# The query's bias as a product on TensorE, and its two parts read from PSUM by ScalarE and VectorE

## Chip, cores and metric

One core of a Trainium2 chip runs the whole program. The metric is the time of one execution on the device in microseconds. TensorE is called PE, VectorE DVE, ScalarE ACT, GpSimd POOL and SyncE SP in the rows; PEld is PE's loading of weights, SPq the queue from which SP issues its DMAs.

## The reference

x is 8 x 1024 x 512, the context 8 x 64 x 512, in float32. There are 16 heads of 32 columns.

```
def _L0_xattn_ref(query, key, value, Wq, bq, Wk, bk, Wv, bv, Wo, bo):
    q = query @ Wq.T + bq
    k = key @ Wk.T + bk
    v = value @ Wv.T + bv
    ...
    scores = jnp.einsum('bqhd,bkhd->bhqk', q, k) / np.sqrt(HEAD_DIM).astype(np.float32)
    probs = jax.nn.softmax(scores, axis=-1)
    out = jnp.einsum('bhqk,bkhd->bqhd', probs, v)
    ...
    return out @ Wo.T + bo
def _L0_ffn_ref(x, w_freq_real, w_freq_imag, bias):
    x_freq = jnp.fft.fft(x, axis=-1)
    y_freq = jnp.einsum('bnd,do->bno', x_freq, w)
    y = jnp.real(jnp.fft.ifft(y_freq, axis=-1))
    return y + bias
x = x + _L0_xattn_ref(_layernorm(x, axis=-1), ctx_1024, ctx_1024, ...)
x = x + _L0_ffn_ref(_layernorm(x, axis=-1), ...)
```

## The kernel before

The 8192 rows of x are cut into 64 tiles of 128 rows (8 per batch). A setup turns and scales the weights, makes keys and values of the context, and folds the Fourier transforms with the complex weights into one real matrix of 512 x 512, called ffn. Then the tiles go through the pipeline.

Every float32 operand of a product is split into two float16 parts, high and low, where low is what high leaves over. A product then takes three passes (high by high, high by low, low by high). A product over 512 columns of input is C = 4 pieces by 3 passes, so 12 matmuls into one bank of PSUM. Left operands are needed turned, which DMA transposes issued by SP do (n1T, qT, probT, oT, n2T).

The order is written out by hand. Each engine has its list of stages with a lag, `staged((lag, stage), ...)`. In step k an engine runs each stage of its list, in the order of the list, on tile k - lag. So the scores (lag 1) of step k are those of tile k-1, and the queries (lag -2) those of tile k+2. Engines don't share a step counter; they meet by semaphores, and `due` puts the waits ahead of an instruction. An engine executes what it has in its written order.

The lists in step k are:

- PE (L1088 on): scores of k-1, queries of k+2, values of k-3, project of k-5, forward of k-7.
- DVE: stat1 of k+6, result of k-8, maximum and shift of k-1, reciprocals of k-3, take_q of k+2, take_o of k-3, o_rest of k-4, residual of k-5, moments1 of k+6, p_rest of k-1, stat2 and moments2 of k-5.
- ACT: first_norm of k+5, place_keys (every fourth step), exponentials and p_high of k-1, n1_high of k+5, second_norm and n2_high of k-6, o_high of k-3, q_high of k+2.
- POOL: n2_rest of k-7, n1_rest of k+4, deviation2 of k-6 (three small instructions), add_bo of k+2, q_rest of k+1, add_bias of k-7, deviation1 of k+6 (three small ones).
- SP: load or store, then the transposes of o (k-4), n1 (k+4), q (k+1), n2 (k-6) and prob (k-1).

The way of a query tile before: PE's `queries` (L1040) leaves 12 products in ps_q. DVE's `take_q` (L799) scales them and adds the bias, which bq_rows holds in every row, into q_sum in SBUF. This frees ps_q for the next tile. ACT's `q_high` rounds q_sum to float16 into q_parts (a call of the helper at L474), POOL's `q_rest` subtracts that from q_sum for the low part (the helper at L383), and SP turns q_parts into qT, which the scores use.

The softmax of a tile: DVE's `maximum` (L805) and `shift` (L811) read the scores in ps_s and write shifted; ACT's `exponentials` (L575) makes prob and `p_high` (L581) its high part; DVE's `p_rest` (L839) makes the low part.

Of the kernel before, what the change touches and what calls it, by code (L numbers as in the profile page):

```python
# [27 lines left out]
P = 128  # L28
# [20 lines left out]
def xattn_ffn_kernel(nc, x, ctx, Wq, bq, Wk, bk, Wv, bv, Wo, bo, w_real, w_imag, bias, cos_sin, identity, out):  # L49
# [21 lines left out]
    with stack:  # L71
# [16 lines left out]
        bq_rows = sb("bq_rows", [P, D], F32)  # L88
        bo_rows = sb("bo_rows", [P, D], F32)
# [44 lines left out]
        q_sum = sb("q_sum", [P, 2, D], F32)  # L134
# [35 lines left out]
        q_made, q_kept, q_hi, q_lo = map(sem, ("q_made", "q_kept", "q_hi", "q_lo"))  # L170
        keys_placed = sem("keys_placed")
# [80 lines left out]
        def _(sp):  # L252
# [27 lines left out]
            sp.dma_start(bv_rows[:], bv.partition_broadcast(P)).then_inc(bv_in, 16)  # L280
            sp.dma_start(bo_rows[:], bo.partition_broadcast(P)).then_inc(rows_in, 16)
# [40 lines left out]
            def load(b, t):  # L322

                if t % TG == 0:
                    group = t // TG
                    if t == 0 and isinstance(b, int):
                        sp.wait_ge(cols_lo, 8)
                        sp.wait_ge(kv_lo, 1)
# [43 lines left out]
        def _(pool):  # L372
# [7 lines left out]
            pool.wait_ge(ones_set, 2)  # L380

# [62 lines left out]
            def q_rest(b, t):  # L444
                due(pool, (q_hi, at(b, t) + 1), alone=True)
                parts_of = q_parts[:, t % 2].rearrange("p g u a d -> p a u g d")
                rest(parts_of[:, LOW], q_sum[:, t % 2].rearrange("p (u g d) -> p u g d", u=2, d=HD),
                     parts_of[:, HIGH]).then_inc(q_lo, 1)

            step = staged((7, n2_rest), (-4, n1_rest), (6, deviation2), (-2, add_bo), (-1, q_rest), (7, add_bias),  # L450
# [19 lines left out]
        def _(act):  # L470
# [112 lines left out]
            def q_high(b, t):  # L583

                due(act, (q_kept, at(b, t) + 1))
                due(act, (q_turned[t % 2], rounds(b, t) * 16))
                if t == 0 and isinstance(b, int):
                    act.wait_ge(a_made, C)
                    act.wait_ge(a_sum, 2 * C)
                high(q_parts[:, t % 2, :, :, HIGH].rearrange("p g u d -> p u g d"),  # L590
                     q_sum[:, t % 2].rearrange("p (u g d) -> p u g d", u=2, d=HD)).then_inc(q_hi, 1)
# [10 lines left out]
            def o_high(b, t):  # L602
# [4 lines left out]
            step = staged((-5, first_norm), (-1, place_keys), (1, exponentials), (1, p_high), (-5, n1_high), (6, second_norm),  # L607
                          (6, n2_high), (3, o_high), (-2, q_high))
# [53 lines left out]
        def _(dve):  # L662
# [92 lines left out]
            def query_factors():  # L755
# [8 lines left out]
                dve.tensor_scalar(bq_rows[:], bq_rows[:], gains[:, 1, PB:PB + 1], None, ALU.mult).then_inc(query_ready, 1)  # L764
# [27 lines left out]
            def take_q(b, t):  # L792
# [140 lines left out]
        def _(pe):  # L933
# [98 lines left out]
            def queries(b, t):  # L1032
                if t == 0 and isinstance(b, int):
                    pe.wait_ge(weight_turned, 16)
                    pe.wait_ge(a_sum, 2)
# [96 lines left out]
```

## Time and profile before

| | us |
|---|---|
| median of 3 runs | 755.85 |
| lowest and highest of the 3 | 755.44, 758.63 |
| the profiled execution | 755.07 |
| its span, first to last instruction | 753.3 |

| engine | busy us | share of the span |
|---|---|---|
| PE | 674.3 | 90% |
| DVE | 617.7 | 82% |
| POOL | 608.0 | 81% |
| ACT | 431.2 | 57% |

Busy is the time in which an engine executes something; waits are not in it. The shares hold for the whole span, setup and drain included. In a timeline row the first number is the start, the second how long it lasts, and a bracket at the end gives the idle time ahead of it with what ended it. The end shown for a DVE or ACT instruction can lie some 0.08 us behind the start of the next one, since the two overlap.

### The profile page before, as it was taken

The numbers are of one execution on the slowest core, as the hardware profiler recorded it, in microseconds if no ns is written. First come the engines' busy times: TensorE is split into PE (matmuls) and PEld (weight loads), VectorE is DVE, ScalarE is ACT, GpSimd is POOL, SyncE is SP. The second block draws the span as 40 slices with busy tenths as digits, with TensorE's granted clock in tenths as the row PEclk, the third lists the DMA queues.
The fourth block names the chain that finished last, engine by engine and source line by source line (L and its number), as shares of the span: only waits on it lengthen the run. The fifth ranks groups of instructions, "written<-read, shape, count | busy, mean of one in ns | idle before, by whom it ended". The sixth has DMA issues, their size and how long they took to land.

```text
span 753.3 us, 18810 instructions
## 1 busy us (share of the span) xinstructions
PE 674.3 (90%) x6332; PEld 361.0 (48%) x6332; DVE 617.7 (82%) x930; ACT 431.2 (57%) x581; POOL 608.0 (81%) x729
## 2 busy tenths in 40 slices
PE   5899766898989999999999999999999999999886
PEld 4788533444445444444444444444444444455432
DVE  2688659999998988888888888888888988889952
ACT  3453565656666665656566656565666666555521
POOL 3145788799998999999999999899989999995553
PEclk9999998999999999999999999999999999999998
DMA  9463599999999999999999999999999999999982
GB/s 274 176 167 114 105 173 174 194 185 215 217 202 219 211 211 213 210 214 216 215 209 214 207 205 213 209 211 218 213 212 208 203 210 217 185 199 190 176 168 84
DMA packets 427908, 147.91 MB, mean 196 GB/s; under 512 B 413792, under 2 KB 415456, under 8 KB 427744
## 3 DMA queue, kind: packets, MB, share of 16 engines
q1 hardware_dynamic: 427872, 147.44, 97.7%
q8 instruction: 21, 0.34, 0.2%
q14 instruction: 15, 0.12, 0.0%
HBM read 26.28 MB, written 16.78 MB: 57 GB/s over the span
## 4 chain that ended last, share of the span: by engine, by line
POOL 32%; PE 26%; issue 15%; DVE 11%; DMA 10%; ACT 3%; SPq 2%; POOLq 1%; DVEq 0%; ACTq 0%
POOL q_parts L383 8%; POOL n_parts L383 7%; PE ps_ffn L1076 7%; PE ps_proj L1065 7%; DMA n2T<-n_parts 7%; POOL rows L430 6%; PE ps_q L1040 6%; POOL rstd L405 4%; POOL vareps L402 2%; DVE most L805 2%; DMA oT<-o_parts 2%; PE ps_o L1053 2%; POOL rows L442 2%; PE ps_s L1027 1%; DVE shifted L811 1%
## 5 line engine op out<-in xcount | busy, mean ns | idle before, releaser
L1076 PE MATMUL ps_ffn<-ffn,n2T 128*128 128x512 f16 x768 | 178.4, 382 | 34.1 <-DMA n2T<-n_parts 33.2
L1040 PE MATMUL ps_q<-WqT,n1T 128*128 128x512 f16 x768 | 181.6, 387 | 2.4 <-DVE q_sum L799 2.4
L1065 PE MATMUL ps_proj<-WoT,oT 128*128 128x512 f16 x768 | 176.3, 379 | 8.2 <-DMA oT<-o_parts 8.2
L383 POOL TENSOR_TENSOR n_parts<-n,n_parts 128x512 f16<-128x512 f32 x128 | 149.7, 1187 | 16.9 <-ACT n_parts L474 15.8
L1076 PEld LDWEIGHTS ps_ffn<-ffn,n2T 128*128 128x128 f16 x768 | 71.1, 98 | 139.7 <-DMA n2T<-n_parts 48.0
L549 ACT ACTIVATE n<-rows,minus_mean,rstd 128x512 f32 (+1 forms) x64 | 52.0, 813 | 148.7 <-POOL minus_mean L415 148.6
L575 ACT ACTIVATE prob<-shifted,factors 128x1024 f32<-128x1024 f32 x64 | 73.4, 1148 | 85.9 <-DVE shifted L811 85.9
L383 POOL TENSOR_TENSOR q_parts<-q_sum,q_parts 128x512 f16<-128x512 f32 x64 | 119.0, 1860 | 0.0
L1040 PEld LDWEIGHTS ps_q<-WqT,n1T 128*128 128x128 f16 x768 | 71.1, 99 | 85.5 <-issue 9.6
L1065 PEld LDWEIGHTS ps_proj<-WoT,oT 128*128 128x128 f16 x768 | 70.6, 98 | 85.3 <-DMA oT<-o_parts 6.3
L839 DVE SCALAR_TENSOR_TENSOR prob_parts<-prob,prob_parts 128x1024 f16<-128x1024 f32 x64 | 89.3, 1395 | 3.0 <-ACT prob_parts L581 2.9
L405 POOL TENSOR_TENSOR rstd<-vareps,minus_half 128x1 f32<-128x1 f32 x128 | 72.4, 566 | 18.3 <-POOL vareps L402 3.1
L430 POOL TENSOR_TENSOR rows<-rows,bias_rows 128x512 f32 (+1 forms) x64 | 85.8, 1341 | 0.0
L789 DVE SCALAR_TENSOR_TENSOR rows<-ps_ffn,factors,rows 128x512 f32 (+1 forms) x64 | 47.8, 747 | 46.2 <-POOL rows L430 32.2
L474 ACT ACTIVATE n_parts<-n 128x512 f16<-128x512 f32 x128 | 79.6, 622 | 6.8 <-DMA n1T<-n_parts 4.1
L442 POOL TENSOR_TENSOR rows<-rows,bo_rows 128x512 f32 (+1 forms) x64 | 81.0, 1266 | 0.1
L811 DVE TENSOR_TENSOR shifted<-ps_s,most 128x1024 f32<-128x1024 f32 x64 | 78.4, 1225 | 2.7
L805 DVE TENSOR_REDUCE most<-ps_s 128x16 f32<-128x1024 f32 x64 | 77.7, 1214 | 2.6 <-PE ps_s L1027 2.6
L851 DVE SCALAR_TENSOR_TENSOR rows<-ps_proj,factors,rows 128x512 f32 (+1 forms) x64 | 48.0, 750 | 26.6 <-PE ps_proj L1065 26.3
L581 ACT ACTIVATE prob_parts<-prob 128x1024 f16<-128x1024 f32 x64 | 67.6, 1057 | 3.0
L415 POOL TENSOR_SCALAR minus_mean<-moments,rstd 128x1 f32<-128x1 f32 x128 | 47.3, 370 | 19.6 <-POOL rstd L405 16.4
L1053 PEld LDWEIGHTS ps_o<-value_blocks,probT 128*128 128x128 f16 x1536 | 55.0, 97 | 14.6 <-DMA probT<-prob_parts 0.3
(132 smaller groups left out, 841.3 us busy)
## 6 DMA issues: line engine op xcount, KB each, us to landing
rows<-in_x_dram SPq DMA_DIRECT2D x32, 512.0 KB, 4.3
out_dram<-rows SPq DMA_DIRECT2D x32, 512.0 KB, 3.6
key_stack<-ffn SPq DMA_DIRECT2D x12, 128.0 KB, 2.7
raw<-in_ctx_dram SPq DMA_DIRECT2D x1, 1024.0 KB, 6.2
raw<-in_L_xattn_Wk_dram SPq DMA_DIRECT2D x4, 256.0 KB, 7.6
raw<-in_L_xattn_Wv_dram SPq DMA_DIRECT2D x1, 1024.0 KB, 10.4
wide<-cos_sin_dram SPq DMA_DIRECT2D x1, 1024.0 KB, 12.6
raw<-n_L_ffn_w_freq_real_dram SPq DMA_DIRECT2D x2, 512.0 KB, 9.4
```

Source lines behind the costliest of these rows:

```text
L383: return pool.tensor_tensor(to, whole, high, ALU.subtract)
L405: pool.tensor_tensor(rstd[:, norm, slot], vareps[:, norm, slot], minus_half[:], ALU.pow).then_inc(done, 1)
L430: pool.tensor_tensor(row, row, bias_rows[:], ALU.add).then_inc(x2b_made, 1)
L442: pool.tensor_tensor(row, row, bo_rows[:], ALU.add).then_inc(xb_made, 1)
L474: return act.activation(to, whole, ACT.Copy)
L575: act.activation(prob[:], shifted[:].rearrange("p h n -> p (h n)"), ACT.Exp, scale=factors[:, SCORES:SCORES + 1]).then_inc(p_made, 1)
L805: dve.tensor_reduce(most[:, t % 2], scores, AX.X, ALU.max).then_inc(s_max, 1)
L811: dve.tensor_tensor(shifted[:], scores, most[:, t % 2].unsqueeze(2).to_broadcast([P, HEADS, KEYS]), ALU.subtract).then_inc(s_shifted, 1)
L839: dve.scalar_tensor_tensor(out=prob_parts[:, t % 2, LOW], in0=prob[:], scalar=2.0 ** P_GAIN, in1=prob_parts[:, t % 2, HIGH], op0=ALU.mult, ...
L1040: last = pe.matmul(ps_q[:], n1T[:, t % 2, left, c], WqT[:, right, :, c, :], start=(c == 0 and i == 0), stop=(c == C - 1 and i == 2))
L1065: last = pe.matmul(ps_proj[:], oT[:, t % 2, left, c], WoT[:, right, :, c, :], start=(c == 0 and i == 0), stop=(c == C - 1 and i == 2))
L1076: last = pe.matmul(ps_ffn[:], n2T[:, t % 2, left, c], ffn[:, right, c], start=(c == 0 and i == 0), stop=(c == C - 1 and i == 2))
```

## The change

The bias of the queries is added by PE. Row 0 and row 64 of a matrix pick_rows are ones and the rest zeros. bq_parts holds the scaled bias rounded to fp32r in its upper 64 rows and what the rounding left over in its lower 64. One product of the two, ahead of the twelve, puts the bias into ps_q. ACT's q_high then reads ps_q itself and scales it. `q_rest` is now a stage of DVE, in the place of take_q in DVE's list: it reads ps_q and the high part and writes the low one. POOL has no part in the queries any more. q_sum is gone. On ACT the stage q_high moves from the end of its list to the place behind p_high. The columns of Wq and bq are laid out on the host by halves, so that ps_q has the order of q_parts.

```diff
@@ -278,6 +280,7 @@
             sp.dma_start(bv_rows[:], bv.partition_broadcast(P)).then_inc(bv_in, 16)
+            sp.wait_ge(rows_picked, 1)
             sp.dma_start(bo_rows[:], bo.partition_broadcast(P)).then_inc(rows_in, 16)
@@ -325,6 +328,7 @@
                         sp.wait_ge(cols_lo, 8)
+                        sp.wait_ge(part_lo, 2)
                         sp.wait_ge(kv_lo, 1)
@@ -378,6 +382,12 @@
             pool.wait_ge(ones_set, 2)
+            pool.memset(bo_rows[:, :P], 0.0).then_inc(ones_row, 1)
+            pool.wait_ge(ones_row, 1)
+            for head in range(2):
+                pool.memset(bo_rows[head * KEYS:head * KEYS + 1, :P], 1.0).then_inc(ones_row, 1)
+            pool.wait_ge(ones_row, 3)
+            pool.tensor_copy(pick_rows[:], bo_rows[:, :P]).then_inc(rows_picked, 1)
@@ -441,13 +451,7 @@
-            def q_rest(b, t):
-                due(pool, (q_hi, at(b, t) + 1), alone=True)
-                parts_of = q_parts[:, t % 2].rearrange("p g u a d -> p a u g d")
-                rest(parts_of[:, LOW], q_sum[:, t % 2].rearrange("p (u g d) -> p u g d", u=2, d=HD),
-                     parts_of[:, HIGH]).then_inc(q_lo, 1)
-
-            step = staged((7, n2_rest), (-4, n1_rest), (6, deviation2), (-2, add_bo), (-1, q_rest), (7, add_bias),
+            step = staged((7, n2_rest), (-4, n1_rest), (6, deviation2), (-2, add_bo), (7, add_bias),
                           (-6, deviation1))
@@ -582,13 +586,14 @@
             def q_high(b, t):
 
-                due(act, (q_kept, at(b, t) + 1))
+                due(act, (q_made, at(b, t) + 1))
                 due(act, (q_turned[t % 2], rounds(b, t) * 16))
...
-                high(q_parts[:, t % 2, :, :, HIGH].rearrange("p g u d -> p u g d"),
-                     q_sum[:, t % 2].rearrange("p (u g d) -> p u g d", u=2, d=HD)).then_inc(q_hi, 1)
+                act.activation(q_parts[:, t % 2, :, :, HIGH].rearrange("p g u d -> p (g u) d"),
+                               ps_q[:].rearrange("p (h d) -> p h d", d=HD), ACT.Identity, bias=0.0,
+                               scale=factors[:, QUERY:QUERY + 1]).then_inc(q_hi, 1)
@@ -604,8 +609,8 @@
-            step = staged((-5, first_norm), (-1, place_keys), (1, exponentials), (1, p_high), (-5, n1_high), (6, second_norm),
-                          (6, n2_high), (3, o_high), (-2, q_high))
+            step = staged((-5, first_norm), (-1, place_keys), (1, exponentials), (1, p_high), (-2, q_high), (-5, n1_high), (6, second_norm),
+                          (6, n2_high), (3, o_high))
@@ -761,7 +766,10 @@
-                dve.tensor_scalar(bq_rows[:], bq_rows[:], gains[:, 1, PB:PB + 1], None, ALU.mult).then_inc(query_ready, 1)
+                link(dve.tensor_scalar(bq_rows[:], bq_rows[:], gains[:, 1, PQ:PQ + 1], 2.0 ** LN_GAIN, ALU.mult, ALU.mult))
+                link(dve.tensor_copy(bq_parts[:], bq_rows[:]))
+                low = slice(P // 2, P)
+                dve.tensor_tensor(bq_parts[low], bq_rows[low], bq_parts[low].bitcast(F32), ALU.subtract).then_inc(query_ready, 1)
@@ -789,15 +797,16 @@
-            def take_q(b, t):
+            def q_rest(b, t):
...
-                due(dve, (q_made, at(b, t) + 1))
-                due(dve, (q_lo, at(b, t) - 1))
-                dve.scalar_tensor_tensor(out=q_sum[:, t % 2], in0=ps_q[:], scalar=factors[:, QUERY:QUERY + 1], in1=bq_rows[:],
-                                         op0=ALU.mult, op1=ALU.add).then_inc(q_kept, 1)
+                due(dve, (q_hi, at(b, t) + 1))
+                parts_of = q_parts[:, t % 2].rearrange("p g u a d -> p a (g u) d")
+                dve.scalar_tensor_tensor(out=parts_of[:, LOW], in0=ps_q[:].rearrange("p (h d) -> p h d", d=HD),
+                                         scalar=factors[:, QUERY:QUERY + 1], in1=parts_of[:, HIGH],
+                                         op0=ALU.mult, op1=ALU.subtract).then_inc(q_lo, 1)
@@ -1031,14 +1040,17 @@
                 if t == 0 and isinstance(b, int):
+                    pe.wait_ge(rows_picked, 1)
+                    pe.wait_ge(query_ready, 3)
...
-                due(pe, (q_kept, at(b, t)))
+                due(pe, (q_lo, at(b, t)))
+                pe.matmul(ps_q[:], pick_rows[:], bq_parts[:], start=True, stop=False)
                 for c in range(C):
                     for i, (left, right) in enumerate(PASSES):
                         last = pe.matmul(ps_q[:], n1T[:, t % 2, left, c], WqT[:, right, :, c, :],
-                                         start=(c == 0 and i == 0), stop=(c == C - 1 and i == 2))
+                                         start=False, stop=(c == C - 1 and i == 2))
                 last.then_inc(q_made, 1)
```

What this does to the queues, for one step of the loop. A row gives the line, the instruction and the semaphores that it waits for. First ACT, from exponentials to o_high; before:

```order
L575 ACTIVATE prob<-shifted,factors 128x1024 [waits p_lo,s_shifted]
L581 ACTIVATE prob_parts<-prob 128x1024 [waits p_turned_1,p_made]
L474 ACTIVATE n_parts<-n 128x512 [waits n1_turned_1,n1_made]
L555 ISA [waits n2_lo,x2_shift]
L555 ACTIVATE n<-rows,minus_mean,rstd 128x512
L474 ACTIVATE n_parts<-n 128x512 [waits n2_turned_0,n2_made]
L474 ACTIVATE o_parts<-o_rows 128x512 [waits o_turned_1,o_kept]
L474 ACTIVATE q_parts<-q_sum 128x2x8x32 [waits q_turned_0,q_kept]
```

The same step of ACT after the change:

```order
L579 ACTIVATE prob<-shifted,factors 128x1024 [waits p_lo,s_shifted]
L585 ACTIVATE prob_parts<-prob 128x1024 [waits p_turned_1,p_made]
L594 ACTIVATE q_parts<-ps_q,factors 128x16x32 [waits q_turned_0,q_made]
L478 ACTIVATE n_parts<-n 128x512 [waits n1_turned_1,n1_made]
L559 ISA [waits n2_lo,x2_shift]
L559 ACTIVATE n<-rows,minus_mean,rstd 128x512
L478 ACTIVATE n_parts<-n 128x512 [waits n2_turned_0,n2_made]
L478 ACTIVATE o_parts<-o_rows 128x512 [waits o_turned_1,o_kept]
```

q_parts moved from the end of the step to the place behind prob_parts, and waits for PE's q_made in place of q_kept of DVE. Next DVE, from maximum to p_rest; before:

```order
L805 TENSOR_REDUCE most<-ps_s 128x16 [waits s_made]
L811 TENSOR_TENSOR shifted<-ps_s,most 128x1024 [waits p_made,s_max]
L825 RECIPROCAL per_sum<-ps_o 128x16 [waits o_made]
L799 SCALAR_TENSOR_TENSOR q_sum<-ps_q,factors,bq_rows 128x512 [waits q_lo,q_made]
L831 TENSOR_TENSOR o_rows<-ps_o,per_sum 128x512 [waits o_lo,o_rec]
L672 TENSOR_TENSOR o_parts<-o_rows,o_parts 128x512 [waits o_hi]
L851 ISA [waits xb_made,proj_made]
L851 SCALAR_TENSOR_TENSOR rows<-ps_proj,factors,rows 128x512
```

After the change:

```order
L814 TENSOR_REDUCE most<-ps_s 128x16 [waits s_made]
L820 TENSOR_TENSOR shifted<-ps_s,most 128x1024 [waits p_made,s_max]
L834 RECIPROCAL per_sum<-ps_o 128x16 [waits o_made]
L807 SCALAR_TENSOR_TENSOR q_parts<-ps_q,factors,q_parts 128x16x32 [waits q_hi]
L840 TENSOR_TENSOR o_rows<-ps_o,per_sum 128x512 [waits o_lo,o_rec]
L677 TENSOR_TENSOR o_parts<-o_rows,o_parts 128x512 [waits o_hi]
L860 ISA [waits xb_made,proj_made]
L860 SCALAR_TENSOR_TENSOR rows<-ps_proj,factors,rows 128x512
```

The place in the row is the same; the instruction writes q_parts, and its wait is now for q_hi, which ACT's q_parts raises. Last POOL, one step from add_bo to n1_rest; before:

```order
L442 TENSOR_TENSOR rows<-rows,bo_rows 128x512
L383 TENSOR_TENSOR q_parts<-q_sum,q_parts 128x2x8x32 [waits q_hi]
L430 ISA [waits n2_made]
L430 TENSOR_TENSOR rows<-rows,bias_rows 128x512
L193 REGISTER_ALU
```

After:

```order
L452 TENSOR_TENSOR rows<-rows,bo_rows 128x512
L440 ISA [waits n2_made]
L440 TENSOR_TENSOR rows<-rows,bias_rows 128x512
L195 REGISTER_ALU
L412 TENSOR_SCALAR vareps<-moments 128x1 [waits x_moments]
```

q_parts has left POOL's row, and the bias add follows the bo add at once.

## Rows read from the trace of the kernel before

**Rows 1.** The page: busy time by engine; the chain that ended last, by engine.
```profile
PE 674.3 (90%) x6332; PEld 361.0 (48%) x6332; DVE 617.7 (82%) x930; ACT 431.2 (57%) x581; POOL 608.0 (81%) x729
...
POOL 32%; PE 26%; issue 15%; DVE 11%; DMA 10%; ACT 3%; SPq 2%; POOLq 1%; DVEq 0%; ACTq 0%
```

**Rows 2.** The chain inside 400 to 424 us: start us, us, what.
```profile
411.34 2.14 POOL q_parts L383
...
421.31 2.14 POOL q_parts L383
```

**Rows 3.** Busy us of the engines in a stretch: from:to, us, each engine; clock, DMA.
```profile
350.00:450.00 100.00, 94.05 (x923) 46.12 (x921) 86.32 (x131) 61.76 (x84) 91.29 (x112) 1.00 1.05 211
```

**Rows 4.** Timeline, VectorE, first steps and tile 61: start us, us, engine, line.
```profile
102.36 1.23 DVE L811 TENSOR_TENSOR shifted<-ps_s,most 128x1024 f32<-128x1024 f32 x1
...
113.61 2.34 DVE L701 SCALAR_TENSOR_TENSOR ffn<-wide,gains,ffn 128x2048 f16<-128x2048 f32 x1
...
147.92 1.22 DVE L811 TENSOR_TENSOR shifted<-ps_s,most 128x1024 f32<-128x1024 f32 x1
...
691.95 1.22 DVE L811 TENSOR_TENSOR shifted<-ps_s,most 128x1024 f32<-128x1024 f32 x1
```

**Rows 5.** Timeline, VectorE, ScalarE and POOL in the steady stretch, one step.
```profile
406.86 1.23 DVE L811 TENSOR_TENSOR shifted<-ps_s,most 128x1024 f32<-128x1024 f32 x1
...
408.12 1.15 ACT L575 ACTIVATE prob<-shifted,factors 128x1024 f32<-128x1024 f32 x1 [0.93 <-DVE shifted L811]
408.17 0.66 DVE L799 SCALAR_TENSOR_TENSOR q_sum<-ps_q,factors,bq_rows 128x512 f32<-128x512 f32 x1
...
408.74 0.68 DVE L831 TENSOR_TENSOR o_rows<-ps_o,per_sum 128x512 f32<-128x512 f32 x1
...
409.34 0.68 DVE L672 TENSOR_TENSOR o_parts<-o_rows,o_parts 128x512 f16<-128x512 f32 x1
409.38 1.06 ACT L581 ACTIVATE prob_parts<-prob 128x1024 f16<-128x1024 f32 x1
...
410.35 0.61 ACT L474 ACTIVATE n_parts<-n 128x512 f16<-128x512 f32 x1
410.45 0.75 DVE L851 SCALAR_TENSOR_TENSOR rows<-ps_proj,factors,rows 128x512 f32 x1 [0.43 <-PE ps_proj L1065]
...
411.21 1.26 DVE L839 SCALAR_TENSOR_TENSOR prob_parts<-prob,prob_parts 128x1024 f16<-128x1024 f32 x1
...
412.39 0.68 DVE L856 BATCH_NORM_STATS2 stats<-rows 128x6 f32 x1
...
413.54 0.69 DVE L817 BATCH_NORM_STATS2 stats<-rows 128x6 f32 x1 [0.18 <-issue]
...
414.92 0.75 DVE L789 SCALAR_TENSOR_TENSOR rows<-ps_ffn,factors,rows 128x512 f32 x1 [0.68 <-POOL rows L430]
...
415.58 1.22 DVE L805 TENSOR_REDUCE most<-ps_s 128x16 f32<-128x1024 f32 x1
...
420.09 1.26 POOL L442 TENSOR_TENSOR rows<-rows,bo_rows 128x512 f32 x1
...
420.94 1.50 DVE L839 SCALAR_TENSOR_TENSOR prob_parts<-prob,prob_parts 128x1024 f16<-128x1024 f32 x1
```

**Rows 6.** Groups by line: xcount, busy us, mean ns, idle before.
```profile
L956 PE MATMUL ps_q<-turned 128*128 128x512 f32 x24 | 5.9, 394 | 0.0
...
L517 ACT ACTIVATE keys<-ps_q,bk_cols 128x512 f32<-128x512 f32 x2 | 1.4, 690 | 1.5 <-PE ps_q L956 1.5
```

**Rows 7.** DMA issues by name: count and median us from issue to landing.
```profile
qT<-q_parts SPq DMA_TRANSPOSE x64, 3.3
```

**Rows 8.** Timeline, PE while the pipeline fills.
```profile
119.08 1.04 PE L1027 MATMUL ps_s<-batch_keys,qT 64*128 64x64 f16 x32 [4.64 <-DVE shifted L811]
...
120.06 4.65 PE L1040 MATMUL ps_q<-WqT,n1T 128*128 128x512 f16 x12
...
132.43 2.75 PE L1065 MATMUL ps_proj<-WoT,oT 128*128 128x512 f16 x12 [2.50 <-DMA oT<-o_parts]
```

More of the change, by code:

```diff
@@ L88, in xattn_ffn_kernel @@
         bq_rows = sb("bq_rows", [P, D], F32)
+        bq_parts = sb("bq_parts", [P, D], F32R)
+        pick_rows = sb("pick_rows", [P, P], F32R)
         bo_rows = sb("bo_rows", [P, D], F32)
@@ L133, in xattn_ffn_kernel @@
         n2T = sb("n2T", [P, 2, 2, C, P], F16)
-        q_sum = sb("q_sum", [P, 2, D], F32)
+        sb("room_of_the_setup", [P, 2, D], F32)
         q_parts = sb("q_parts", [P, 2, PAIRS, 2, 2, HD], F16)
@@ L169, in xattn_ffn_kernel @@
             sem, ("x_stats", "x_moments", "x_var_eps", "x_rstd", "x_shift", "n1_made", "n1_hi", "n1_lo"))
-        q_made, q_kept, q_hi, q_lo = map(sem, ("q_made", "q_kept", "q_hi", "q_lo"))
-        keys_placed = sem("keys_placed")
+        q_made, q_hi, q_lo = map(sem, ("q_made", "q_hi", "q_lo"))
+        keys_placed, rows_picked, ones_row = map(sem, ("keys_placed", "rows_picked", "ones_row"))
         s_made, s_max, s_shifted, p_made, p_hi, p_lo = map(
@@ L860, in moments2 @@
                 dve.bn_aggr(moments[:, 1, t % 4], stats[:, 1, t % 2]).then_inc(x2_moments, 1)
-            step = staged((-6, stat1), (8, result), (1, maximum), (1, shift), (3, reciprocals), (-2, take_q),
+            step = staged((-6, stat1), (8, result), (1, maximum), (1, shift), (3, reciprocals), (-2, q_rest),
                           (3, take_o), (4, o_rest), (5, residual), (-6, moments1), (1, p_rest), (5, stat2),
@@ L1119, in given @@
         args.append(nc.dram_tensor(name, a.shape, _mybir.dt.from_np(a.dtype), kind="ExternalInput").ap())
+    by_half = _np.arange(inputs["L0_xattn_bq"].size).reshape(2, 8, -1).transpose(1, 0, 2).ravel()
     for name in _INS:
-        given(f"in_{name}_dram", _np.ascontiguousarray(inputs[name]))
+        laid = inputs[name][by_half] if name in ("L0_xattn_Wq", "L0_xattn_bq") else inputs[name]
+        given(f"in_{name}_dram", _np.ascontiguousarray(laid))
     width = inputs["x"].shape[-1]
```

## The prediction, made before the changed kernel was run

> **What bounds the kernel now.** The page comes first: PE is busy 90% of the span, DVE 82%, POOL 81%, and the chain that ended last lies on POOL for 32% and on PE for 26% [rows 1]. Shares of a whole span don't say which engine sets the pace, so the next view is the chain inside one steady stretch. There it is a run of POOL instructions, one behind the other: q_parts, rows, the small rstd work, n_parts, rows, q_parts again, with 9.97 us from one q_parts to the next (411.34 to 421.31) [rows 2]. The stretch from 350 to 450 us holds 100/9.9 = 10.1 such steps; PE is busy 94.05 us of it, so 9.3 us a step, with the clock at its full 2.4 GHz level (1.00) [rows 3]. So POOL's queue sets the step, PE is 0.6 us behind it, and DVE, busy 86.32 us or 8.5 us a step, has about 1.3 us of air. From the first VectorE "shifted" (tile 0, 102.36) to that of tile 6 (147.92) there are 6 steps of the filling pipeline, 45.6 us. From tile 6 to tile 61 (691.95) there are 55 steps in 544.0 us, 9.89 us each [rows 4].
>
> **What the change takes away.** POOL's q_parts, 2.14 us a step in the steady stretch [rows 2]. POOL's own round becomes 9.97 - 2.14 = 7.8 us, and POOL stops being the bound. On VectorE take_q (0.66 us at 408.17 [rows 5]) is replaced by q_rest, which also reads PSUM once and SBUF once over 512 elements: no change in work, 0.66 us again. On ScalarE q_high is one ACTIVATE in place of another. Its source becomes PSUM and its scale a column of SBUF. Bounds are 0.61 us (the n_parts row at 410.35 [rows 5]) and 0.69 us (ps_q with a bias column, L517 [rows 6]); I take 0.65.
>
> **What it adds on PE.** One product of 128x512 in fp32r ahead of the twelve. The 24 key products into ps_q have this shape and type and took 5.9 us busy, 0.25 us each [rows 6]. PE's step becomes 9.3 + 0.25 = 9.6 us. The memsets and the copy of POOL, and the copy and the subtraction of the bias on VectorE, stand once in the setup. VectorE's part is two instructions over 512 elements, at 0.66 to 0.69 us each [rows 5] some 1.3 us, most of it inside a wait for ScalarE's parts; the load of x now waits for part_lo too, which is there before cols_lo. I put the setup at +2 us, with the second reason below, between 0 and +5.
>
> **What it moves, and the wait that this makes.** This is the term that decides. VectorE's q_rest of tile k+2 stands where take_q stood: behind maximum, shift and the reciprocals, ahead of take_o. take_q waited for PE alone. q_rest waits for q_hi, so for ScalarE's q_high of the same tile. And q_high stands in ScalarE's program directly behind exponentials and p_high of tile k-1, and exponentials waits for the shift that VectorE has just finished. Both queues run in their written order (the rows of the order above). So in every step VectorE ends shift, and then stands idle until ScalarE has gone through exponentials, p_high and q_high; queued behind the waiting q_rest are take_o, o_rest, residual, moments1, p_rest, both statistics, result, maximum, and the next shift. Nothing can run past it. Before, VectorE filled exactly this time with 3.1 us of work: from 408.09, the end of shift, to p_rest at 411.21 [rows 5].
>
> That is a closed round, and its length is a sum of rows [rows 5]:
> From shift to q_rest: 0.03 to the start of exponentials (408.09 to 408.12), 1.26 to p_high (409.38), 0.97 to the next ACTIVATE (410.35), 0.65 for q_high, 0.03 for the hand-over back (taken as that of shift to exponentials): 2.94 us.
> From q_rest to the end of the next shift, start to start where the next instruction followed at once: q_rest 0.66 (as q_sum), take_o 0.60 (408.74 to 409.34), o_rest 0.68, residual and moments1 0.76 (410.45 to 411.21), p_rest 1.18 (to 412.39), stat2, moments2 and the issue time behind them 1.15 (to 413.54), stat1 0.69, result 0.66 (414.92 to 415.58), maximum 1.22, shift 1.23: 8.83 us. Where I took a whole duration because the next one waited here (q_sum's, o_rest, stat1), about 0.26 us must go again, since an instruction that doesn't wait begins some 0.08 us before the end shown for the one ahead of it (408.74 against 408.17 + 0.66).
> Together 2.94 + 8.83 - 0.26 = 11.5 us a step. The low end is 11.2: p_high as close behind exponentials as their 1.15 us allow, no issue time ahead of stat1, q_high at 0.61. The high end is 11.85: p_rest takes 1.50 instead of 1.26 when it meets a POOL instruction, as at 420.94 [rows 5], q_high takes 0.69, and 0.05 stands for the hand-over back.
>
> Do the others hold 11.5? Count from the end of shift. PE takes 9.6 us; its queries wait for q_lo at about +3.7, which releases ps_q, and its scores for the next tile are then done some 6 us before maximum wants them. POOL takes 7.8. The transposed q of tile k+1 starts about +8 and lands 3.3 us later [rows 7], at +11; ScalarE wants it (q_turned, for q_high of tile k+3) at +13.7. So VectorE and ScalarE alone set the step.
>
> **The sum.** Steady: 55 x (11.5 - 9.89) = +88.5 us. The filling steps: the same round without the stages that don't run yet. Without result, residual, stat2, moments2, take_o and o_rest it is 8.1 us (step 1 and 2, the second with the 2.3 us of the ffn split [rows 4]), then 8.7, 9.3, and twice 10.85: 58.2 against 45.6, +12.6 us. Ahead of tile 0's shift, q_high of tile 2 waits for the transposed q of tile 0 as before, but now VectorE waits with it: within the +2. The drain from tile 61 on has no q in it: 0, at most 3 us less. In all 88.5 + 12.6 + 2 = +103 us. The profiled execution took 755.07 us (span 753.3, 1.8 around it) and so becomes 858.2; the median of the three runs lies 0.8 higher, which gives 859. I take 858.5.
>
> **A rule beside it.** p_rest and POOL's q_parts overlap in the steady stretch: q_parts took 2.14 us at 411.34, and p_rest 1.50 at 420.94, where it began before POOL's rows add (420.09 + 1.26) had ended [rows 2, 5]. The Trainium skill, "SBUF — State Buffer", section "Who interferes with whom", says that a VectorE instruction with two SBUF inputs and a GpSimd instruction that reads SBUF exclude each other, and the later one waits for the whole of the earlier. By that rule, the trace agrees: 421.35 plus a clean p_rest ends near 422.5. By the rows, without the page: p_rest could wait up to a POOL add's 1.26 us in each step. In my round it doesn't, since moments1, directly ahead of p_rest, is what releases POOL's next instruction, and that one is small.
>
> **The rivals.** (1) POOL's relief is all that counts: if q_high ran in ScalarE's idle time ahead of exponentials (0.93 us [rows 5]), VectorE would not wait, and PE would be next at 9.6: 55 x (9.6 - 9.89) = -16 us, about 740. It decides as soon as q_hi is there when the reciprocals end. Against it: the written order and the dependence of exponentials on shift; I see no way around them. 3%.
> (2) The round holds, and something adds to it: over 878. Either p_rest or o_rest meets a POOL add after all (up to 1.26 x 55 = 69 us, 928), or PE's clock falls. After a gap of 4.64 us twelve q products took 4.65 us instead of 2.75, after one of 2.50 the projection took its 2.75 [rows 8]. PE will be idle 11.5 - 9.6 = 1.9 us a step; if it came in one long gap, a group would cost 1.9 us more, still inside the 6 us that PE has. 6%.
> (3) The round is there but shorter than 11.2, under 842, because hand-overs and starts cost less than the rows with waits suggest. 5%.
>
> **How the numbers follow.** Forecast 86%: 55 x 11.2 to 55 x 11.85 with the rest unchanged is 842 to 878, and this is the range, with 14% outside. By the 0.5% that a measurement of this kernel can tell: slower 0.96, faster 0.03 (rival 1), same 0.01 (a weak form of it).
>
> **What would show it.** VectorE's wait ahead of q_rest should be the largest of the waits, put down to ScalarE's q_parts, about 2.5 us in each of 61 steps (less than 2.94, by the reciprocals in between). Shift to shift 11.5 us; VectorE's busy share falls to about 72% and POOL's to 59%, PE's to about 80%, and the chain that ended last runs through VectorE and ScalarE, with POOL under 5%. The clock stays at 1.00 in the steady stretch. If shift to shift is under 10 us, the order doesn't bind as I read it; if it is over 12, or PE's waits for q_lo are long, a second loop is in it.

## The result and the profile after

| | before | after |
|---|---|---|
| median, us (4 runs each, side by side) | 756.75 | 872.43 |
| lowest and highest | 755.44, 758.63 | 870.21, 874.35 |
| span of the profiled execution | 753.3 | 868.4 |
| mean granted clock of PE in it | 0.986 | 0.951 |

The changed kernel is slower: ratio 1.153, 95% interval 1.149 to 1.157. The time lies 14 us above the forecast of 858.5 and inside its range.

From the page of the kernel after: busy times, the clock in 40 slices, the instruction queue, the chain by engine and VectorE's new instruction (columns as in [rows 1]; the last ends with the idle time ahead of it and its releaser).

```profile
PE 726.9 (84%) x6396; PEld 384.4 (44%) x6396; DVE 603.9 (70%) x932; ACT 436.9 (50%) x581; POOL 512.7 (59%) x669
...
PEclk9999988999998999999989999899999999999989
...
q8 instruction: 66, 1.08, 0.5%
...
DVE 38%; issue 20%; PE 16%; ACT 12%; DMA 6%; POOL 3%; SPq 2%; DVEq 2%; ACTq 1%; POOLq 0%
...
L807 DVE SCALAR_TENSOR_TENSOR q_parts<-ps_q,factors,q_parts 128x512 f16<-128x512 f32 x64 | 47.8, 747 | 160.2 <-ACT q_parts L594 160.2
```

POOL has left the chain (3%, where [rows 1] had 32%). Two things are to be seen. VectorE's q_parts has 160.2 us of idle time ahead of it, all put down to ScalarE's q_parts. And the clock row has an 8 in three slices of the steady stretch, the 13th, 21st and 26th, where the kernel before has nines throughout; in the row q8, the instruction queue, stand 66 packets where the kernel before had 21.

The waits after (columns: who waits, for what; us in all, times, longest; "issue" is idle time in which the profile shows nothing that the engine waited for):

```profile
POOL vareps L412 <- DVE moments L830: 212.0, 61, 6.8
ACT prob L579 <- DVE shifted L820: 168.5, 64, 5.9
...
DVE q_parts L807 <- ACT q_parts L594: 160.2, 61, 5.9
...
PEld ps_s L1036 <- issue: 53.2, 66, 3.7
...
PE ps_s L1036 <- issue: 24.8, 10, 3.6
```

61 waits of 160.2/61 = 2.63 us is the new wait of the prediction. It is the largest of VectorE's waits. The prediction had it as the largest of all, which it isn't: POOL and ScalarE wait longer in sum, as the rows show. The last row is not in the prediction: PE stands still at the scores, and the trace shows nothing that it waits for.

A step after, timeline of VectorE, to be held against [rows 5]:

```profile
408.12 1.23 DVE L820 TENSOR_TENSOR shifted<-ps_s,most 128x1024 f32<-128x1024 f32 x1
409.26 0.25 DVE L834 RECIPROCAL per_sum<-ps_o 128x16 f32<-128x16 f32 x1
412.23 0.75 DVE L807 SCALAR_TENSOR_TENSOR q_parts<-ps_q,factors,q_parts 128x512 f16<-128x512 f32 x1 [2.72 <-ACT q_parts L594]
412.89 0.68 DVE L840 TENSOR_TENSOR o_rows<-ps_o,per_sum 128x512 f32<-128x512 f32 x1
...
414.84 1.19 DVE L848 SCALAR_TENSOR_TENSOR prob_parts<-prob,prob_parts 128x1024 f16<-128x1024 f32 x1
...
419.38 1.23 DVE L820 TENSOR_TENSOR shifted<-ps_s,most 128x1024 f32<-128x1024 f32 x1
```

And ScalarE's side of a step:

```profile
443.30 1.15 ACT L579 ACTIVATE prob<-shifted,factors 128x1024 f32<-128x1024 f32 x1 [1.48 <-DVE shifted L820]
444.48 1.06 ACT L585 ACTIVATE prob_parts<-prob 128x1024 f16<-128x1024 f32 x1
445.45 0.67 ACT L594 ACTIVATE q_parts<-ps_q,factors 128x512 f16<-128x512 f32 x1
```

From shift to shift are 11.26 us, 2.72 of them idle, and ScalarE goes without a gap through exponentials, p_high and q_high meanwhile.

The shifts of tiles 11 to 61 lie 10.5 to 11.6 us apart, with an exception: after tile 14 and then after every eighth, five times in all, a step takes 13.3 to 13.9 us, and in three of the five the next one 12.6 to 13.2. One of these places, timeline of PE after:

```profile
449.66 0.26 PE L1036 MATMUL ps_s<-batch_keys,qT 64*128 64x64 f16 x6 [1.44 <-issue]
453.51 0.87 PE L1036 MATMUL ps_s<-batch_keys,qT 64*128 64x64 f16 x26 [3.59 <-issue]
454.32 0.79 PE L1049 MATMUL ps_q<-bq_parts,pick_rows 128*128 128x512 f32 x1
454.91 4.51 PE L1052 MATMUL ps_q<-WqT,n1T 128*128 128x512 f16 x12
```

and VectorE beside it:

```profile
454.43 1.23 DVE L814 TENSOR_REDUCE most<-ps_s 128x16 f32<-128x1024 f32 x1 [1.64 <-PE ps_s L1036]
```

PE stands for 1.44 us, does 6 of the 32 score products, halts for 3.59 us, does the rest, and then its twelve query products take 4.51 us instead of 2.75 [rows 8]. The engine had been idle, and the granted clock of the next stretch is 0.50, its lower level, 1.2 GHz (columns as in [rows 3]):

```profile
454.90:457.00 2.10, 2.10 (x6) 0.78 (x6) 1.98 (x2) 0.00 (x0) 2.04 (x3) 0.50 1.68 158
```

Maximum waits for the scores. The prediction had these scores ready 6 us early.

### The profile page after: what moved, and what is told of

Same layout as the page of the kernel before. It is cut to its first block, busy times and chain, and to the rows that moved or that the text cites. A ratio compares the mean times of both kernels' runs of the same rounds, so it can differ in the third digit from the quotient of the medians.

```text
span 868.4 us, 18782 instructions
## 1 busy us (share of the span) xinstructions
PE 726.9 (84%) x6396; PEld 384.4 (44%) x6396; DVE 603.9 (70%) x932; ACT 436.9 (50%) x581; POOL 512.7 (59%) x669
## 3 DMA queue, kind: packets, MB, share of 16 engines
q8 instruction: 66, 1.08, 0.5%
## 4 chain that ended last, share of the span: by engine, by line
DVE 38%; issue 20%; PE 16%; ACT 12%; DMA 6%; POOL 3%; SPq 2%; DVEq 2%; ACTq 1%; POOLq 0%
DVE shifted L820 7%; ACT prob L579 7%; DVE most L814 7%; ACT q_parts L594 4%; PE ps_ffn L1088 4%; DVE o_rows L840 4%; PE ps_q L1052 4%; DVE stats L865 4%; DVE o_parts L677 3%; DVE rows L860 3%; DVE rows L797 3%; PE ps_proj L1077 3%; DMA n2T<-n_parts 3%; DVE prob_parts L848 2%; DMA oT<-o_parts 2%
## 5 line engine op out<-in xcount | busy, mean ns | idle before, releaser
L1088 PE MATMUL ps_ffn<-ffn,n2T 128*128 128x512 f16 x768 | 186.5, 395 | 58.4 <-DMA n2T<-n_parts 57.5
L412 POOL TENSOR_SCALAR vareps<-moments 128x1 f32<-128x1 f32 x128 | 70.7, 553 | 237.1 <-DVE moments L830 212.0
L1077 PE MATMUL ps_proj<-WoT,oT 128*128 128x512 f16 x768 | 181.4, 387 | 15.1 <-DMA oT<-o_parts 14.9
L1052 PE MATMUL ps_q<-WqT,n1T 128*128 128x512 f16 x768 | 192.2, 404 | 0.0
L807 DVE SCALAR_TENSOR_TENSOR q_parts<-ps_q,factors,q_parts 128x512 f16<-128x512 f32 x64 | 47.8, 747 | 160.2 <-ACT q_parts L594 160.2
L1088 PEld LDWEIGHTS ps_ffn<-ffn,n2T 128*128 128x128 f16 x768 | 74.0, 101 | 167.4 <-DMA n2T<-n_parts 75.6
L553 ACT ACTIVATE n<-rows,minus_mean,rstd 128x512 f32 (+1 forms) x64 | 52.1, 814 | 167.2 <-POOL minus_mean L425 167.2
L440 POOL TENSOR_TENSOR rows<-rows,bias_rows 128x512 f32 (+1 forms) x64 | 81.1, 1268 | 0.0
L848 DVE SCALAR_TENSOR_TENSOR prob_parts<-prob,prob_parts 128x1024 f16<-128x1024 f32 x64 | 77.8, 1215 | 0.2 <-ACT prob_parts L585 0.2
L1036 PE MATMUL ps_s<-batch_keys,qT 64*128 64x64 f16 x2048 | 43.7, 194 | 29.5 <-issue 24.8
L559 ACT ACTIVATE n<-rows,minus_mean,rstd 128x512 f32 (+1 forms) x64 | 51.4, 803 | 20.2 <-POOL minus_mean L425 20.2
## 6 DMA issues: line engine op xcount, KB each, us to landing
raw<-in_L_xattn_Wv_dram SPq DMA_DIRECT2D x1, 1024.0 KB, 10.4
wide<-cos_sin_dram SPq DMA_DIRECT2D x1, 1024.0 KB, 12.6
```

The costliest lines, as they stand in the source:

```text
L440: pool.tensor_tensor(row, row, bias_rows[:], ALU.add).then_inc(x2b_made, 1)
L848: dve.scalar_tensor_tensor(out=prob_parts[:, t % 2, LOW], in0=prob[:], scalar=2.0 ** P_GAIN, in1=prob_parts[:, t % 2, HIGH], op0=ALU.mult, ...
L1052: last = pe.matmul(ps_q[:], n1T[:, t % 2, left, c], WqT[:, right, :, c, :], start=False, stop=(c == C - 1 and i == 2))
L1077: last = pe.matmul(ps_proj[:], oT[:, t % 2, left, c], WoT[:, right, :, c, :], start=(c == 0 and i == 0), stop=(c == C - 1 and i == 2))
L1088: last = pe.matmul(ps_ffn[:], n2T[:, t % 2, left, c], ffn[:, right, c], start=(c == 0 and i == 0), stop=(c == C - 1 and i == 2))
```

## Experiments

What was open: whether VectorE's place for q_rest (the round) makes the steady loss; what the added product costs; and where the halts of PE come from. The kernel before gave 754.6 to 756.0 in these runs.

**The low part taken later.** From the kernel after:

```diff
-            step = staged((-6, stat1), (8, result), (1, maximum), (1, shift), (3, reciprocals), (-2, q_rest),
-                          (3, take_o), (4, o_rest), (5, residual), (-6, moments1), (1, p_rest), (5, stat2),
+            step = staged((-6, stat1), (8, result), (1, maximum), (1, shift), (3, reciprocals),
+                          (3, take_o), (4, o_rest), (5, residual), (-6, moments1), (-2, q_rest), (1, p_rest), (5, stat2),
```

> The changed kernel (872.4 us) with one stage moved: VectorE's q_rest stands behind moments1, just ahead of p_rest, in place of behind the reciprocals. Nothing is added or left out. Theory (closed round): VectorE has take_o, o_rest, residual and moments1 to do while ScalarE goes through exponentials, p_high and q_high, so the wait of 2.6 us a step for q_hi shrinks to a few tenths, and the next bound is PE: its work of 9.3 + 0.25 us a step, plus the stalls of about 3.3 us once per batch that PE shows in the changed kernel and not before. 55 x 9.7 + about 20 gives 750 to 775 us. Rival (the place of the wait doesn't matter, reading PSUM one behind the other with the host's new layout is what costs): 860 to 875 us, with VectorE's wait for q_hi only moved.

811.57 us (ratio 1.074, 1.070 to 1.078). The undisturbed steps, which took 11.3 to 11.6 us, take 9.34 to 9.7 now, so the round is the loss in them. The total missed its expectation: once in eight steps stands a pair of 15 to 16.7 and 12.5 to 13.9 us, and four tiles later one of 10.4 to 10.9. PE of this kernel there:

```profile
431.18 0.87 PE L1036 MATMUL ps_s<-batch_keys,qT 64*128 64x64 f16 x26 [2.98 <-issue]
431.98 0.79 PE L1049 MATMUL ps_q<-bq_parts,pick_rows 128*128 128x512 f32 x1
432.58 5.18 PE L1052 MATMUL ps_q<-WqT,n1T 128*128 128x512 f16 x12
```

The same halt, in a kernel where PE has little to spare, costs 9 to 11 us each time (the pair less two steps of 9.65).

**The bias product left out.** From the kernel after:

```diff
-                pe.matmul(ps_q[:], pick_rows[:], bq_parts[:], start=True, stop=False)
...
-                                         start=False, stop=(c == C - 1 and i == 2))
+                                         start=(c == 0 and i == 0), stop=(c == C - 1 and i == 2))
```

> The changed kernel without the bias product: the query's bias is left out of the computation, PE issues 12 products in place of 13 for a tile (8 matmuls and 8 weight loads fewer in the loop over batches). The round of VectorE and ScalarE is untouched. Theory (instruction fetch): in the changed kernel about ten fetches of 16 KB a batch run in the instruction queue between 250 and 650 us, where the kernel before had next to none, and PE stalls once per batch in the middle of the scores, for about 3.3 us, with a low clock behind it; with the loop back at its old number of PE instructions both go, and 6 x 3.3 to 4 us come back: 848 to 854 us, with the clock at 1.00 from 250 to 650 us. Rival (the stall is the wait of the scores for SP's transposes or for shift, a product more or less doesn't matter): 870 to 873 us and the same stalls.

851.32 us (1.127, 1.124 to 1.131). The steps are 11.26 to 11.58 with a 12.0 once a batch, and the halts are gone, with the instruction queue back at the count of before:

```profile
q8 instruction: 21, 0.34, 0.2%
```

Removing 64 products, 16 us of work at 0.25 us, won 21 us, though PE isn't the bound. What was won is the halts.

**One more copy in the round.** ScalarE copies prob once more between p_high and q_high, from the kernel after:

```diff
+                due(act, (again, at(b, t)))
+                act.activation(room[:].rearrange("p a d -> p (a d)"), prob[:], ACT.Copy, scale=2.0 ** P_GAIN).then_inc(again, 1)
```

> The changed kernel with one more ScalarE instruction a step, between p_high and q_high: the same copy of 1024 columns as p_high, written to a spare place (nothing of the computation changes). ScalarE has over 5 us of idle time a step. Theory (closed round): it lies on the round, so each of the 61 steps with a q gets longer by its start-to-start time of about 1.0 us: 872 + 61 x 1.0 = 930 to 937 us. Rival (the step is set by something else, PE with its stalls or VectorE's work alone): ScalarE's idle time takes it, 872 to 880 us.

921.58 us, 49 more than after and 8 under the low end of what was expected. The undisturbed step went from 11.26 to 12.20 us (+0.94; from p_high to the next instruction are 0.97 us in [rows 5]). ScalarE is busy 56 of 100 us in this kernel, and yet what is added to it lengthens every undisturbed step: it is inside the round. Over 61 steps that would be 57 us. The pairs of steps at the halts grew by less: all five together are 12.5 us longer in the kernel after than they are with the loop moved, and here about 7, as a longer step leaves PE more air.

**Only POOL's relief.** From the kernel before, q_rest left out from tile 2 on, its waits put on q_hi:

```diff
             def q_rest(b, t):
+                if not isinstance(b, int) or b or t > 1:
+                    return
```

> The kernel before (756.8 us) with POOL's q_rest left out from tile 2 on: the low part of the queries is not computed (tiles 0 and 1 leave their values there), all else is as before. It shows what POOL's relief alone is worth. Theory: POOL's round falls from 9.97 to 7.8 us, PE with 9.3 us of work a step comes next, with small waits: 9.45 us a step in place of 9.89, so 755 - 55 x 0.44 = 731 us, within 724 to 742. Rival 1 (VectorE is next, with 8.5 us and the waits between it and ScalarE): also near 9.6 to 9.8 us a step, 745 to 752 us. Rival 2 (POOL was not the bound): 756 us.

738.44 us (0.977, 0.973 to 0.981), steps near 9.45. One window of it (columns: busy us and count of PE, PEld, DVE, ACT and POOL, clock, DMA share, GB/s):

```profile
350.00:450.00 100.00, 98.56 (x974) 48.53 (x973) 93.90 (x139) 63.52 (x87) 81.89 (x107) 1.00 1.09 222
```

With POOL relieved PE is full at once, 98.56 of 100 us. It is not shown to be the only bound. The chain that ended last lies on SP's queue, and from 400 to 430 us almost wholly so: SP issues one transpose behind the other.

```profile
SPq 58%; PE 12%; DVE 10%; issue 9%; DMA 5%; ACT 3%; POOL 3%; POOLq 0%; DVEq 0%; ACTq 0%
```

POOL's relief by itself brings 17 us.

**One more product in the kernel before:**

```diff
+                pe.matmul(ps_q[:], n1T[:, t % 2, HIGH, 0], WqT[:, HIGH, :, 0, :], start=True, stop=True)
```

> The kernel before (755.5 us) with PE's first product of the queries issued twice (the second starts the sum anew, so nothing of the computation changes): 8 matmuls and 8 weight loads more in PE's loop over batches, 1549 instructions in place of 1533, as many as in the changed kernel. Theory (fetch of PE's loop): about 45 fetches of 16 KB more in the instruction queue (66 in place of 21), one stall of 3 to 3.6 us in the scores per batch, and twelve products at the low clock behind it; PE has 0.6 us of air a step, so most of 5 to 6 x 4 to 7 us shows: 775 to 795 us. Rival (the fetches come from something else in the changed kernel, or have no price): 755 to 760 us, 21 fetches.

798.15 us (1.057, 1.054 to 1.061), 3 above the expected range. Nothing else of the change is in it, and the halts are there, PE in its timeline:

```profile
411.38 0.27 PE L1027 MATMUL ps_s<-batch_keys,qT 64*128 64x64 f16 x6 [1.93 <-issue]
414.97 0.88 PE L1027 MATMUL ps_s<-batch_keys,qT 64*128 64x64 f16 x26 [3.32 <-issue]
```

with 66 packets on the instruction queue. So the halts need neither fp32r nor pick_rows; a thirteenth product is enough.

**Late low part and no product**, the first two edits together:

> The kernel of the late q_rest (811.6 us) without the bias product (the query's bias is left out of the computation). Theory: both causes are gone, the wait of VectorE and the fetches of PE's loop. In that run the four or five stalls cost 16.7 + 13.5 - 2 x 9.65 = 11 us each, and five or six of them plus 0.25 us a step come back: 811.6 - 6 x 11 - 8 = 738 us, within 728 to 748, with PE next (9.3 us a step). Rival (the late q_rest has a bound of its own in SP's queue or in VectorE): steps stay at 9.7 us or more outside the stalls, 750 to 765 us.

750.50 us (0.994, 0.992 to 0.997), above the expected 728 to 748 and at the low end of the rival's numbers. The steps, 9.34 to 9.7 with a 10.1 in eight, are not the rival's. Tiles 0 to 6 take 55.9 us, 10.3 more than before, which the sum had left out.

**POOL relieved with take_q kept.** From the kernel before: q_rest on VectorE from SBUF ahead of p_rest, q_high behind p_high.

```diff
-            step = staged((7, n2_rest), (-4, n1_rest), (6, deviation2), (-2, add_bo), (-1, q_rest), (7, add_bias),
+            step = staged((7, n2_rest), (-4, n1_rest), (6, deviation2), (-2, add_bo), (7, add_bias),
...
-                          (3, take_o), (4, o_rest), (5, residual), (-6, moments1), (1, p_rest), (5, stat2),
+                          (3, take_o), (4, o_rest), (5, residual), (-6, moments1), (-2, q_rest), (1, p_rest), (5, stat2),
```

> A version that may beat both: the kernel before with take_q and the bias in q_sum as it was, but q_rest on VectorE (from SBUF, behind moments1) in place of POOL, and ScalarE's q_high behind p_high. PE's code is that of before. VectorE gets 64 x 0.65 us more work, 8.5 + 0.65 = 9.2 us a step, PE has 9.3, POOL 7.8. Theory: no closed round with a wait in it, no fetches: 9.5 to 9.7 us a step, 735 to 748 us. Rival (VectorE with 9.2 us of work and its unavoidable waits is the bound): 10 us a step or more, 755 to 775 us.

768.81 us (1.017, 1.014 to 1.021): the rival's number, with steps of 9.94 us on average from tile 6 to 61. Its window shows VectorE at 97.49 of 100 us:

```profile
350.00:450.00 100.00, 93.55 (x921) 46.09 (x920) 97.49 (x141) 61.99 (x83) 77.61 (x101) 1.00 1.01 209
```

In the steady steps two VectorE passes over the query cost what POOL's one did (9.94 against 9.89 us), and tiles 0 to 6 take 53.7 us instead of 45.6. With the product, which makes one of the passes superfluous, the steps come to 9.60 (both causes mended, below).

**PE's loop moved, nothing else.** 64 products of one column ahead of the loop, from the kernel after:

```diff
+            for n in range(64):
+                pe.matmul(ps_spare[:, 400 + n:401 + n], WqT[:, HIGH, 0, 0, :], WqT[:, HIGH, 0, 0, 0:1], start=True, stop=True)
             step(0, -2)
```

> The changed kernel (872.4 us) with 64 products of one column ahead of the pipeline, into an unused place (nothing of the computation changes): 128 more instructions ahead of PE's loop, so that the loop lies half a fetch block of 16 KB further on, at the same length. Theory A (the length of the loop decides whether it stays loaded): the fetches of the loop stay at 9 a batch and the stalls too, 872 to 880 us. Theory B (how the loop lies against the blocks decides): the stalls go, about 852 to 858 us.

853.02 us, 19.4 under the kernel after, with more work in it. No halt, 22 packets, clock 1.00 from 350 to 450 us. The halts depend on where the loop lies, not on its length alone.

**The low part by halves**, even tiles on VectorE and odd ones on POOL, from the kernel before:

```diff
             def q_rest(b, t):
+                if t % 2 == 0:
+                    return
```

> A version that may beat both: the kernel before, with the low part of the queries made by VectorE (late, from SBUF) for even tiles and by POOL for odd tiles, and ScalarE's q_high behind p_high. Nothing is added or left out. Per step on average POOL has 9.97 - 1.07 = 8.9 us, VectorE 8.5 + 0.33 = 8.8, PE 9.3. Theory: PE comes first, with the small waits of the run without the low part (9.45 us a step): 738 to 748 us. Rival (an odd step and an even step don't level out, since each is as long as its own longest engine: 9.97 with POOL's part and 10.04 with VectorE's): 755 to 765 us.

755.47 us over 12 runs (0.999, 0.997 to 1.001): no gain, the rival's number. Steps of 9.0 to 9.6 us alternate with steps of 10.2 to 10.3, and VectorE is busy 96.8 of 100 us.

**Both causes mended**, the late low part and the moved loop:

> The changed kernel, whole and with its bias product, with both causes repaired: q_rest late on VectorE (as in the run of 811.6 us) and 64 products of one column ahead of PE's loop (as in the run of 853.0 us). Theory (the two causes add up and are all there is): as the run without the product (750.5 us) plus at most 0.25 us a step, 66 steps: 752 to 768 us, 21 or 22 fetches, no stall in the scores. Rival (a third cause tied to the product, for example its fp32r weight load): over 775 us.

755.08 us over 10 runs (0.999, 0.997 to 1.001). The wait ahead of q_rest is 0.71 us at 409.69 where it was 2.72, and PE is full:

```profile
350.00:450.00 100.00, 99.94 (x980) 50.74 (x980) 93.53 (x137) 66.30 (x90) 80.17 (x106) 1.00 1.07 220
```

Full as PE is, the chain from 400 to 430 us still goes round VectorE and ScalarE (shift, exponentials, q_high, q_rest, p_rest): the late q_rest has shortened the round until it is about as long as PE's work, and has not taken it away.

The two edits together take back the whole loss, 872.4 - 755.1 = 117 us. How it divides between them depends on the order: the loop's place first gives 872.4 - 853.0 = 19 us and the place of q_rest then 98; the place of q_rest first gives 872.4 - 811.6 = 61 us and the loop's place then 56. In the long round PE has air and swallows most of each halt, in the short one it has next to none.

**Moved by 16 instructions only** (`range(8)` for `range(64)`), from the kernel after:

> The changed kernel (872.4 us) with 8 products of one column ahead of PE's loop, 16 instructions in place of the 128 of the run of 853.0 us. If a block is 16 KB and an instruction 64 bytes, a loop of 1549 instructions lies in 7 blocks, or in 8 when it begins within the last 12 or so of a block's 256. Theory B2 (the changed kernel's loop touches 8 blocks, by bad luck): 16 instructions are enough to push its beginning into the next block: 852 to 856 us, 21 or 22 fetches. Rival (another rule of placement, such as which block of the program begins the loop): unchanged, 870 to 876 us, 66 fetches.

852.91 us, 21 packets, no halt, as expected. One eighth of the shift does the same.

**q_rest behind p_rest**, in the mended kernel, to save the filling steps:

```diff
-                          (3, take_o), (4, o_rest), (5, residual), (-6, moments1), (-2, q_rest), (1, p_rest), (5, stat2),
+                          (3, take_o), (4, o_rest), (5, residual), (-6, moments1), (1, p_rest), (-2, q_rest), (5, stat2),
```

> The repaired changed kernel (755.1 us, late q_rest and shifted loop) with q_rest one place further back on VectorE, behind p_rest. In that run the steady steps are 9.54 us with PE busy all the time (tile 6 to 61: 528 us, 16 less than before the change), but the six filling steps take 56.6 us against 45.6 before, since VectorE still waits up to 2.9 us for q_hi there, and p_rest then takes 2.14 us instead of 1.2, beside a POOL instruction. Theory: with p_rest in the wait, a filling step loses the idle time and the doubled p_rest, about 1.5 us each, and the steady steps stay with PE: 744 to 750 us, faster than both kernels. Rival (q_lo comes 1.2 us later for PE, which has no air left): steady steps of 9.8 us and more, 757 to 775 us.

762.22 us (1.008, 1.005 to 1.010): the expectation missed. The first three steps got shorter (7.24, 9.73 and 7.18 us for 8.73, 11.95 and 8.67), the next four longer, and the 55 steps from tile 6 to 61 take 533.3 us for 528.1. PE while the pipeline fills:

```profile
138.76 0.77 PE L1049 MATMUL ps_q<-bq_parts,pick_rows 128*128 128x512 f32 x1 [3.06 <-DVE q_parts L807]
139.33 5.24 PE L1052 MATMUL ps_q<-WqT,n1T 128*128 128x512 f16 x12
```

ps_q is kept until the low part is read. Taken later still, it makes PE wait, and the wait costs PE its clock: 0.51 from 139.3 to 144.4 us, 5.24 us for the twelve products. The rival had named this wait, but its steady steps of 9.8 us are 9.70.

## Why the prediction was right, and where not

By its own steps, in us. The kernel with the loop moved by 16 instructions (852.91) shows them without the halts:

| step | predicted | after | loop moved by 16 |
|---|---|---|---|
| tile 0's shift, against 102.36 | +2 | +4.1 | +4.3 |
| tiles 0 to 6, against 45.6 | 58.2 | 56.3 | 56.3 |
| mean step, tiles 6 to 61 | 11.5 | 11.61 | 11.39 |
| from tile 61's shift to the end, against 61.35 | 0 | +5.5 | +0.2 |
| span | 856.4 | 868.4 | 850.8 |

**The closed round: right, in place and size.** The sum gave 11.5 us with 11.2 to 11.85 as bounds; with the loop moved, steps take 11.26 to 11.58, and one in each batch 12.0, where VectorE idles 0.6 us for no cause that the trace shows. q_high takes 0.67 (0.65 was taken) and q_rest 0.75 where 0.66 was taken. p_rest takes 1.19 (the median of 64), with no POOL add beside it, as argued: rival 2's collision didn't come. Moving q_rest behind moments1 shortened the undisturbed steps by 1.9 us, and a copy on ScalarE inside the round lengthened them by 0.94.

**Fill and setup: within about 2 us** each, with opposite signs, so that they cancel.

**POOL's relief: right.** Rival 1 put it at 16 us in the 55 steps, with PE next at 9.6. The kernel with both causes mended comes nearest to its condition, that VectorE not wait (0.71 us of wait remain): its 55 steps take 528.1 us instead of 544.0 [rows 4], 16 less. That the relief alone gives 738.4 us, so near the rival's 740, is in part luck: its 55 steps take 9.6 us each although its PE has only 9.3 us of work in one. The mended kernel stands at 755.1 all the same: its filling steps take 56.6 us instead of 45.6, tile 0's shift comes 4.4 later, and from tile 61's shift to the end it takes 3.7 more. The gain goes to setup, fill and drain, which rival 1 had left as they were.

**The added product: the step that failed.** "PE's step becomes 9.3 + 0.25 = 9.6 us", with air of 6 us ahead of maximum, priced it at nothing. As work it does cost nothing: the kernel after without it (851.32) and with it but with the loop moved (852.91) differ by 1.6 us. In the kernel as it stands it costs 872.4 - 851.3 = 21 us. The thirteenth product lengthened PE's loop by 8 products and their weight loads a batch, and in the place where that loop then lay PE stood still at the head of each repeated batch: 45 more packets of 1.08 MB/66 = 16.4 KB, nine for each of five repeats, and five pairs of halts, the first of 1.4 to 2.0 us and the second of 3.0 to 3.6.

The air was mis-sized too. PE and VectorE of the kernel with the loop moved by 16:

```profile
406.25 2.76 PE L1088 MATMUL ps_ffn<-ffn,n2T 128*128 128x512 f16 x12 [1.48 <-DMA n2T<-n_parts]
408.94 0.64 PE L1036 MATMUL ps_s<-batch_keys,qT 64*128 64x64 f16 x32
```

```profile
414.08 1.21 DVE L814 TENSOR_REDUCE most<-ps_s 128x16 f32<-128x1024 f32 x1
```

The scores end at 409.58, 4.5 us ahead of maximum and not 6: the count had left out PE's wait for the transposed n2, here 1.48 us. The two halts of 1.44 and 3.59 us use up more than that, and maximum waited.

**The clock: failed, and the drain with it.** "The clock stays at 1.00 in the steady stretch": it was 0.95 from 250 to 650 us, and with the loop moved it is 1.00 there. The busy shares don't tell of it: VectorE 70% for the 72 foreseen, POOL 59% for 59, and PE's 84% for 80 is 83% with the loop moved too. The drain, put at 0 to -3, took 5.5 us more. No halt lies in it. PE waits there for the transposed o, once 4.44 us and once 3.39, and each time twelve products at the lower clock follow (5.17 and 5.30 us). With the loop moved the drain is at +0.2, but the mended kernel, without any halt, has +3.7. So its cause stays open.

**The total: in the range, with some luck.** The halts, of which the forecast knew nothing, cost 872.4 - 852.9 = 19.5 us. Without them it would have been 5.6 us too high, as the steps are 0.11 us shorter than the sum, 6 us in 55. The two errors have opposite signs, and what is left, 14 us, fits into a range that was made for the length of the round.

**What the halts are.** Shown: they come with a thirteenth product in either kernel, they come with 45 more packets on the instruction queue, and 16 or 128 instructions ahead of the loop take both away. They stand at the head of the loop's body, which begins with the scores: one ahead of the first product, one behind the sixth, so behind six products and six weight loads, 12 instructions. The Trainium skill, "Runtime: NRT & Kernel Launch", section "Instruction fetch mechanics", has instructions fetched in blocks of 16 KiB, 256 instructions. The packets of 16.4 KB agree with the block. The same section says that a taken branch whose target isn't in the current window of two blocks must wait for a fetch of the target's block. In the kernel before, the loop, six blocks or more by that size (an estimate from the page's figure), branches back without such a fetch: its instruction queue has no packet between 250 and 550 us. There the measurement decides.

The reading that fits all the runs: PE can keep a loop loaded if it touches few enough blocks, a loop that touches one more is fetched anew in each repeat, and a small shift can take that block away. The 12 instructions ahead of the long halt fit a loop that begins 12 instructions before a block ends. Which blocks were touched no run here shows, so this stays an inference.

## What to carry to other kernels

When a reader of PSUM is moved from one engine to another, write down what each engine's queue holds ahead of it: an instruction that waits for another engine's late stage closes a round through both queues. If its length, a sum of rows, is more than any engine's work in a step, it is the new step whatever the busy shares are. An instruction more in a loop has a second price beside its own duration: compare the count on the instruction queue, and the clock row, before trusting a comparison of two kernels; 16 instructions ahead of the loop were worth 2% here, and 128 were worth 7% where PE had no air. And weigh the relief of a bound against all that the rearrangement moves: here it won 16 us in the 55 steady steps, and setup, fill and drain took them back (4.4, 11.0 and 3.7 us).

## Not expected of the hardware

- PE's loop in the kernel before ran with 2 packets on the instruction queue between 250 and 650 us; with 16 instructions more per repeat there were 40. The changed kernel has 40 too. With its loop at the same length and 16 instructions further back it has 1.
- VectorE's o_parts, two inputs in SBUF, takes 0.68 us, but 1.52 us where it starts 0.29 us behind a POOL add (the kernel without product and with the late q_rest). Its rows of VectorE and of POOL:

```profile
434.64 1.52 DVE L677 TENSOR_TENSOR o_parts<-o_rows,o_parts 128x512 f16<-128x512 f32 x1
```

```profile
434.35 1.27 POOL L440 TENSOR_TENSOR rows<-rows,bias_rows 128x512 f32 x1
```

  It ends 0.54 us behind the end of POOL's add (436.16 against 435.62), near its own 0.68: it ran when POOL was through. By the rule of the Trainium skill that the prediction quotes ("SBUF — State Buffer", section "Who interferes with whom") the later one waits for the whole of the earlier; the trace agrees.
